# A lone front half of a mixture layer reordered as a wavefront over quarters, and another order of issue in the gating steps

## The diff under test

In the gating, SLOTS is issued as two calls, one for each half b. TensorE issues XNT of the pair after the next and CT of the next between the halves, and DT behind them; ScalarE takes the squares of half 0 first, then comb, xnT, disp, then the squares of half 1; VectorE writes yn of half 1 one pair later. In the experts, ALONE becomes a written-out list in which the four quarters are interleaved, with banks of their own for the slots (0, 1), the inner slots (2, 3, one pair for all quarters where there were two in turn), their turns (4) and slots2 (1, 0); VectorE's inner step is cut into var and scale; the doubling of yk and both splits of w1 have their own places in the list; and the first of the two loads of yk for expert 0 has 4 tiles instead of 8. The other experts keep their orders and banks.

```diff
-        def SLOTS(i):
-            pe.wait_ge(d_exp, i + 1)
-            for b in two:
-                if i:
-                    pe.wait_ge(sl_y, 2 * (i - 1) + b + 1)
-                elif b == 0:
-                    pe.wait_ge(kv_ev, NI)
-                else:
-                    pe.wait_ge(y_g, 2 * NI)
-                for h in two:
-                    for r in two:
-                        for q in (2 * h, 2 * h + 1):
-                            rows = slice(32 * q, 32 * q + 32)
-                            ins = mm(slots(b, q), dT[i % 2][rows, 2 * b + r, :], xn[rows, 2 * i + b, r, :],
-                                     start=r == 0, stop=r == 1)
-                    if h == 0:
-                        ins.then_inc(sl_half, 1)
-                        pe.wait_ge(sl_half, 2 * i + b + 1)
-                ins.then_inc(sl_mm, 1)
+        def SLOTS(i, b):
+            if b == 0:
+                pe.wait_ge(d_exp, i + 1)
+            if i:
+                pe.wait_ge(sl_y, 2 * (i - 1) + b + 1)
+            elif b == 0:
+                pe.wait_ge(kv_ev, NI)
+            else:
+                pe.wait_ge(y_g, 2 * NI)
+            for h in two:
+                for r in two:
+                    for q in (2 * h, 2 * h + 1):
+                        rows = slice(32 * q, 32 * q + 32)
+                        ins = mm(slots(b, q), dT[i % 2][rows, 2 * b + r, :], xn[rows, 2 * i + b, r, :],
+                                 start=r == 0, stop=r == 1)
+                if h == 0:
+                    ins.then_inc(sl_half, 1)
+                    pe.wait_ge(sl_half, 2 * i + b + 1)
+            ins.then_inc(sl_mm, 1)
 
         XNT(0)
         LOG(0)
         LOGT(0)
+        XNT(1)
+        CT(0)
+        DT(0)
         for i in range(NI):
-            if i + 1 < NI:
-                XNT(i + 1)
-            CT(i)
-            DT(i)
             if i + 1 < NI:
                 LOG(i + 1)
                 LOGT(i + 1)
-            SLOTS(i)
+            SLOTS(i, 0)
+            if i + 2 < NI:
+                XNT(i + 2)
+            if i + 1 < NI:
+                CT(i + 1)
+            SLOTS(i, 1)
+            if i + 1 < NI:
+                DT(i + 1)
...
             if i + 1 < NI:
                 comb(i + 1)
                 disp(i + 1)
+            if i:
+                yn_(i - 1, 1)
             yn_(i, 0)
-            yn_(i, 1)
+        yn_(NI - 1, 1)
...
-        def gates(i):
+        def comb(i):
             act.wait_ge(cT_mm, i + 1)
             if i >= 2:
                 act.wait_ge(s_cT[i % 2], 16 * (i // 2))
...
             act.wait_ge(dT_mm, i + 1)
             if i >= 2:
...
         xnT_(0)
+        xnT_(1)
+        comb(0)
+        disp(0)
         for i in range(NI):
+            ss_(i, 0)
             if i + 1 < NI:
-                xnT_(i + 1)
-            gates(i)
-            ss_(i, 0)
+                comb(i + 1)
+            if i + 2 < NI:
+                xnT_(i + 2)
+            if i + 1 < NI:
+                disp(i + 1)
             ss_(i, 1)
...
-INNER = [("inner", 0), ("inner", 1), ("turn_inner", 0), ("turn_inner", 1), ("inner", 2), ("turn_inner", 2),
-         ("turn_inner", 3), ("inner", 3), ("turn_inner", 4), ("turn_inner", 5), ("turn_inner", 6), ("turn_inner", 7)]
-ALONE = [s for s in FRONT if s[0] == "turn_slots"] + INNER
-ALONE = ALONE + [s for s in FRONT if s not in ALONE] + [("turn_disp", 2), ("turn_disp", 3)] + SLOTS2[4:] + [("bias", 0)] + [("turn_comb", q) for q in range(TE // 4)]
+ALONE = [
+    ("turn_slots", 0), ("turn_slots", 1), ("means", 0), ("turn_slots", 2), ("turn_slots", 3), ("inner", 0), ("means", 1),
+    ("turn_slots", 4), ("var", 0), ("turn_slots", 5), ("scale", 0), ("inner", 1), ("turn_inner", 0), ("means", 2),
+    ("turn_inner", 1), ("var", 1), ("scale", 1), ("turn_slots", 6), ("turn_slots", 7), ("logits", 0), ("means", 3),
+    ("turn_inner", 2), ("inner", 2), ("turn_inner", 3), ("turn_logits", 0), ("exp", 0), ("var", 2), ("double", 0),
+    ("scale", 2), ("logits", 1), ("turn_inner", 4), ("inner", 3), ("sums", 0), ("turn_inner", 5), ("turn_logits", 1),
+    ("var", 3), ("logits", 2), ("turn_disp", 0), ("scale", 3), ("slots2", 0), ("turn_logits", 2), ("split", 0),
+    ("turn_inner", 6), ("turn_inner", 7), ("exp", 1), ("sums", 1), ("slots2", 1), ("logits", 3), ("exp", 2), ("sums", 2),
+    ("turn_disp", 1), ("split", 1), ("turn_logits", 3), ("slots2", 2), ("slots2", 3), ("exp", 3), ("sums", 3),
+    ("turn_disp", 2), ("slots2", 4), ("slots2", 5), ("turn_disp", 3), ("slots2", 6), ("slots2", 7), ("bias", 0),
+] + [("turn_comb", q) for q in range(TE // 4)]
...
-    INNER_BANKS = ((5, 6), (0, 1))
+    FIRST_TILES = 4
+
+    def slots_bank(k, i):
+        return i % 2 if k is None else 5 + i % 2
+
+    def inner_banks(k):
+        return (2, 3) if k is None else (5, 6)
+
+    def turn_inner_bank(k):
+        return 4 if k is None else 7
+
+    def slots2_bank(k, i):
+        return (1, 0)[i % 2] if k is None else S2_BANKS[i % 4]
...
-            for h in two:
-                tiles = slice(h * TE // 2, (h + 1) * TE // 2)
+            half = FIRST_TILES if isinstance(f, int) and f == 0 else TE // 2
+            for h, tiles in enumerate((slice(0, half), slice(half, TE))):
                 sp.dma_start(yk[:, tiles, 0:D], src[:, tiles, :]).then_inc(s_yk[h], 16)
...
-            if i == 4:
+            if i == (FIRST_TILES // 2 if k is None else 4):
                 pe.wait_ge(s_yk[1], 16 * f + 16)
...
                 pe.wait_ge(s_ws, 16 * f + 16)
-                pe.wait_ge(yT_ev, 8 * f + 8)
+                if k is not None:
+                    pe.wait_ge(yT_ev, 8 * f + 8)
             pe.wait_ge(mean, NR * f + r + 1)
-            if exists(NR * f + r - (2 if k is None else 1)):
-                pe.wait_ge(se_n, NR * f + r - (2 if k is None else 1) + 1)
+            if exists(NR * f + r - 1):
+                pe.wait_ge(se_n, NR * f + r)
...
                 pe.wait_ge(yk_dup, f + 1)
-            if i == 0:
-                if k is not None:
-                    pe.wait_ge(u_act, 16 * k + 15)
+            if k is None:
+                if i < 2:
+                    pe.wait_ge(yT_ev, 8 * f + 8)
+                else:
+                    pe.wait_ge(s2_lo, 2 * NQ * f + i - 1)
+            elif i == 0:
+                pe.wait_ge(u_act, 16 * k + 15)
             elif i < 3:
                 pe.wait_ge(d_sub, NQ * f + NQ)
             elif i == 3:
-                if k is not None:
-                    pe.wait_ge(u_act, 16 * k + 16)
...
+            else:
+                pe.wait_ge(s2_lo, 2 * NQ * f + 2 * NQ)
...
-        def inner(f, k, r):
+        def var(f, r):
             i = NR * f + r
-
             dve.wait_ge(se_sq, i + 1)
             if exists(i - 1):
                 dve.wait_ge(se_r, i)
             v.tensor_scalar(s_sv[:, :], s_ss[:, :], 1.0 / D, NS * 1e-6 / D, ALU.mult, ALU.add).then_inc(se_v, 1)
+
+        def scale(f, k, r):
+            i = NR * f + r
             dve.wait_ge(se_r, i + 1)
...
-            if i == 7:
-
-                for h in two:
-                    act.wait_ge(s_yk[h], 16 * f + 16)
-                f_(yk[:, :, D:D + DB], yk[:, :, P:D], ACT.Copy).then_inc(yk_dup, 1)
+            if i == 7 and k is not None:
+                double(f)
+
+        def double(f):
+            for h in two:
+                act.wait_ge(s_yk[h], 16 * f + 16)
+            f_(yk[:, :, D:D + DB], yk[:, :, P:D], ACT.Copy).then_inc(yk_dup, 1)
 
         def inner(f, k, r):
...
         def run(order, k, f):
-            if k is None:
-                split_w1(0, 0)
             for name, i in order:
                 if name == "turn_slots":
-                    turn_slots(f, i)
+                    turn_slots(f, k, i)
+                elif name == "double":
+                    double(f)
+                elif name == "split":
...
                 elif name == "bias":
-                    split_w1(f, 1)
+                    if k is not None:
+                        split_w1(f, 1)
...
```

More of the change, by code:

```diff
@@ L989, in gates, with disp @@
             f(cT[i % 2][:, :, :].rearrange("p b s -> p (b s)"), bank[2], ACT.Exp).then_inc(c_exp, 1)
+        def disp(i):
             act.wait_ge(dT_mm, i + 1)
@@ L1336, in _, with turn_slots @@
         mm, tr = nc.tensor.matmul, nc.tensor.transpose
-        def turn_slots(f, i):
+        def turn_slots(f, k, i):
             if i == 0:
@@ L1354, in turn_slots @@
                 for t in two:
-                    ins = tr(bank[5 + i % 2][0:F, (2 * c + t) * P:(2 * c + t + 1) * P], yk[:, 2 * i + t, c * F:(c + 1) * F], ident)
+                    ins = tr(bank[slots_bank(k, i)][0:F, (2 * c + t) * P:(2 * c + t + 1) * P], yk[:, 2 * i + t, c * F:(c + 1) * F], ident)
             ins.then_inc(yT_mm, 1)
@@ L1361, in inner, with turn_inner @@
                 pe.wait_ge(s_ws, 16 * f + 16)
-                pe.wait_ge(yT_ev, 8 * f + 8)
+                if k is not None:
+                    pe.wait_ge(yT_ev, 8 * f + 8)
             pe.wait_ge(mean, NR * f + r + 1)
```

(84 more changed lines are left out.)

## The program it belongs to

```python
xg = xn.reshape(b, G, g, d)
phi = _l2norm(slots1) * scale
logits1 = jnp.einsum('bGgd,esd->bGges', xg, phi)
disp1 = jax.nn.softmax(logits1, axis=2)
comb1 = jax.nn.softmax(logits1.reshape(b, G, g, E1 * S1), -1)
slots = jnp.einsum('bGgd,bGges->bGesd', xg, disp1)
yn = _l2norm(slots) * scale * gamma2[None, None, :, None, :]
means = yn.reshape(b, G, E1, m, ns, d).mean(axis=4)
se2 = jnp.einsum('bGkmd,kdf->bGkmf', means, w_slot2)
se2 = se2.reshape(b, G, E1, m, E2, d).transpose(0, 1, 2, 4, 3, 5)
se2 = _l2norm(se2) * scale
logits2 = jnp.einsum('bGksd,bGkemd->bGksem', yn, se2)
disp2 = jax.nn.softmax(logits2, axis=3)
comb2 = jax.nn.softmax(logits2.reshape(b, G, E1, S1, E2 * m), -1)
slots2 = jnp.einsum('bGksd,bGksem->bGkemd', yn, disp2)
u = jnp.einsum('bGkemd,kedh->bGkemh', slots2, w1) + b1[None, None, :, :, None, :]
v, gate = jnp.split(u, 2, axis=-1)
act = v * jax.nn.gelu(gate)
o = jnp.einsum('bGkemh,kehd->bGkemd', act, w2) + b2[None, None, :, :, None, :]
out2 = jnp.einsum('bGkpd,bGksp->bGksd', o.reshape(b, G, E1, E2 * m, d), comb2)
out = jnp.einsum('bGPd,bGgP->bGgd', out2.reshape(b, G, E1 * S1, d), comb1)
```

## Where the time went without the edit

| | us |
|---|---|
| median of 3 runs | 1568.01 (1565.11 to 1571.31) |
| the profiled execution | 1566.15 |
| its span in the profile | 1564.3 |
| TensorE busy (matmul) | 1346.8 (86%) |
| VectorE busy | 901.4 (58%) |
| ScalarE busy | 697.6 (45%) |
| GpSimd busy | 424.7 (27%) |

### Profiler output for the unedited kernel

One profiled execution on the slowest core, in us unless ns is written; L12 is line 12 of the kernel. 1 busy time (PEld: TensorE's weight loads), 2 busy tenths in 40 slices (PEclk: granted clock), 3 DMA queues, 4 the chain that ended last, 5 costly groups with the idle time before them and its releaser, 6 DMA issues. The chain is left out here.

```text
span 1564.3 us, 26795 instructions
## 1 busy us (share of the span) xinstructions
PE 1346.8 (86%) x9528; PEld 1079.4 (69%) x9528; DVE 901.4 (58%) x1847; ACT 697.6 (45%) x1480; POOL 424.7 (27%) x343
## 2 busy tenths in 40 slices
PE   4389999999888884689999999999999999999744
PEld 2266666666566662577888878878888788787633
DVE  7637777777765553554754656547546566473234
ACT  5365655556334443254544444545444445353100
POOL 3504433444432221122213232222222322222100
PEclk9999999999999996899999999999999999999977
DMA  2000000000012225033352532522525325236887
GB/s 38 0 1 22 22 22 11 22 22 22 21 71 108 109 109 174 0 84 82 88 156 73 153 98 71 166 80 80 164 73 157 93 67 166 80 89 204 235 270 255
DMA packets 150887, 146.95 MB, mean 94 GB/s; under 512 B 9553, under 2 KB 145842, under 8 KB 150802
## 3 DMA queue, kind: packets, MB, share of 16 engines
q1 hardware_dynamic: 146450, 139.53, 29.9%
q10 hardware_dynamic: 4352, 6.29, 1.1%
HBM read 91.26 MB, written 41.94 MB: 85 GB/s over the span
## 5 line engine op out<-in xcount | busy, mean ns | idle before, releaser
L1807 POOL TENSOR_TENSOR x_w1l<-x_w1r,x_w1h 128x1024 fp32r<-128x1024 f32 x64 | 152.0, 2375 | 388.6 <-ACT x_w1h L1708 388.6
L1768 ACT ACTIVATE x_gl<-pair,x_b1T 128x512 f32<-128x512 f32 x128 | 88.0, 687 | 250.7 <-PE pair L1467 249.6
L1640 DVE SCALAR_TENSOR_TENSOR x_av<-pair,x_b1T,x_gl 128x512 f32<-128x512 f32 x128 | 95.8, 750 | 158.4 <-ACT x_gl L1768 158.4
L1483 PE MATMUL pair<-x_w2r,x_av 128*128 128x192 f32 x1024 | 177.9, 327 | 6.9 <-DVE x_av L1640 6.3
L1483 PEld LDWEIGHTS pair<-x_w2r,x_av 128*128 128x128 f32 x1024 | 167.0, 190 | 15.1 <-DVE x_av L1640 8.0
L1463 PE MATMUL pair<-x_sAh,x_w1h 128*128 128x512 f32 x256 | 113.0, 441 | 9.9 <-POOL x_w1l L1807 7.0
L811 DVE RECIPROCAL a_rden<-a_den 96x512 f32<-96x512 f32 x32 | 107.0, 3343 | 2.7 <-ACT a_den L952 2.7
L1464 PE MATMUL pair<-x_sAl,x_w1h 128*128 128x512 f32 x256 | 100.5, 393 | 0.0
L1466 PE MATMUL pair<-x_sB,x_w1h 128*128 128x512 f32 x256 | 100.3, 392 | 0.0
L1465 PE MATMUL pair<-x_sAh,x_w1l 128*128 128x512 f32 x256 | 100.3, 392 | 0.0
L1467 PE MATMUL pair<-x_sB,x_w1l 128*128 128x512 f32 x256 | 100.2, 391 | 0.0
(11 more groups left out here) (212 smaller groups left out, 2980.8 us busy)
## 6 DMA issues: line engine op xcount, KB each, us to landing
x_w1r<-in_L_ffn_w SPq DMA_DIRECT2D x64, 256.0 KB, 3.2
x_w1r<-in_L_ffn_w SPq DMA_DIRECT2D x128, 128.0 KB, 3.1
yn_d<-a_qp SPq DMA_DIRECT2D x16, 768.0 KB, 3.4
arena<-yn_d SPq DMA_DIRECT2D x16, 768.0 KB, 6.7
x_w2r<-in_L_ffn_w SPq DMA_DIRECT2D x32, 384.0 KB, 3.3
x_oS<-x_os SPq DMA_DIRECT2D x128, 96.0 KB, 2.2
c_o2b<-o_d SPq DMA_DIRECT2D x16, 768.0 KB, 10.2
h_d<-a_h SPq DMA_DIRECT2D x16, 384.0 KB, 2.4
```

What stands on the lines that cost most here:

```text
L1483: ins = mm(out, av[:, (NHC * e + h) % (NHC + 2), cols], w2r[e % 2][:, h, :], start=h == 0, stop=h == NHC - 1)
L1640: v.scalar_tensor_tensor(av[:, n % (NHC + 2), :], bank[n % 2][:, :], b1T[:, c:c + 1], gl[n % 2][:, :], ALU.add, ALU.mult).then_inc(u_act, 1)
L1768: f_(gl[n % 2][:, :], bank[2 + n % 2][:, :], ACT.Gelu_apprx_tanh, bias=b1T[:, c:c + 1]).then_inc(u_gl, 1)
L1807: p.tensor_tensor(w1l[j % 2][:, :, :, :].rearrange("p a c n -> p (a c n)"), w1r[j % 2][:, :, :, :].rearrange("p a c n -> p (a c n)"), w1h[ ...
```

## Expected

The prediction took both stages to be bound by a serial chain that leaves TensorE waiting, not by the busiest engine. Gating 12 us plus front half 15 us gave 27 us off 1568: 1542 us predicted, range 1530 to 1556.

## On the chip

The kernel now needs 1.2% less time.

The kernel after takes 1548.08 us (median of 4 runs, 1545.89 to 1550.71) against 1567.26 for the kernel before (1565.11 to 1571.31). The ratio is 0.988, with a 95% interval of 0.9858 to 0.9901: about 19 us less. The profiled execution has a span of 1548.9 us against 1564.3.

What follows compares the result with a forecast made beforehand.

Steps and rivals of the forecast that it cites:

- ScalarE's split of w1 holds up the front half: Front half of expert 0: moving the split back and shrinking the first load frees 8.2 us or a little more.
- w_slot2 takes back about 3 us: Front half of expert 0: w_slot2, queued behind the rows, takes back about 3 us of the 8.2 us freed.
- The overlap of the quarters is worth 10 us: Front half of expert 0: overlapping one quarter's logits with the next's inner slots wins 10 of 19 idle us, despite shared banks.
- The gating falls to a period of 8.9 to 9.1 us: Gating: period per pair falls from 9.75 us, short of the 8.35 us floor as half 1 awaits yn; 12 us over 16 pairs.
- The strongest way to a slower kernel: Expert 0's front: wavefront queues wait on one another, TensorE clocks lower, front grows 20 us: 1576 us; slower given 0.03.

## Afterwards

### Why the prediction was right in its total and wrong in some of its steps

The main cause of the gain is the lone front half of expert 0. With its reorder alone (the gating as before) the kernel took 1549.88 us against 1564.58, a ratio of 0.9914 (0.9887 to 0.9941), about 13.5 us of 1567. The rest comes from the gating: with the new gating order alone it took 1560.36 us against 1567.28, ratio 0.996 (0.9937 to 0.9983), about 6.3 us. The forecast was 1542 us, and the kernel takes 1548.08. The forecast's terms were 12 us for the gating and 15 for the front half; they add up to 27, which would be 1541, where 19 were measured. The total lies in the stated range of 1530 to 1556 although the gating came to half of its term.

**ScalarE's split of w1 holds up the front half; moving it frees about 8 us.** Right. With nothing but the split moved and the first load cut to 4 of 16 tiles the kernel gained 6.7 us and its front half shrank from 85.6 to 78.4. With the wavefront in place and only the split put back first, the kernel took 1554.52 us, by the ratios 6.3 more than after, and the front half grew from 71.9 to 80.1. The row to read in before was ScalarE's first eviction at 617.13 us, while the turned slots had been on TensorE since 608.91.

**w_slot2 takes back about 3 us.** Too much. The first inner matmul after starts at 612.22 us, when the load of w_slot2 lands, but TensorE had turned slots until 611.80 and its idle time there is 0.42 us. VectorE had the means of the first quarter at 610.56, so that with w_slot2 on hand the inner slots could have begun 1.7 us earlier at the most. The early start was worth 6.3 to 6.7 us where the forecast came to a net 5.2; that difference is too small for the intervals to confirm.

**The overlap of the quarters is worth 10 us; with the early start, 15 us for the front half in all.** About right, 13.5 measured. The part that is left when the early start is taken out is 6 to 7 us (13.5 less the 6.7 of the early start alone; 12.5 gained with the split put back, less the gating's 6.3), a third below the 10 of the forecast; each of these differences is uncertain by some 4 us or more, so that 10 is not ruled out. The prediction was right that one shared pair of banks slows the chain of the inner slots: it began 11.4 us earlier and ended 1.5 us later, 30.9 us in place of 18.1, as the banks and the steps between make each quarter wait for the one before. What shrank is the way from its end to the first expert matmul, 43.7 to 27.3 us. Part of the slowness is the clock. The first two of the four inner matmul groups took 5.49 and 4.51 us after, the last two 2.75 each; the granted clock was 0.53 between 603 and 620 us, near its lower level of 1.2 GHz, as TensorE came out of the wait for the loads, and 0.72 between 620 and 626. "TensorE: Matmul & The Clock Gate" of the Trainium skill (Part 1) names these two levels, half and full, and the lengths 5.49 and 2.75 agree with them.

**The gating falls to a period of 8.9 to 9.1 us, 12 us in all.** This is the step that missed most: the period is 9.23 and the gain about 6.3 us, half of the forecast. The forecast took 8.35 us of TensorE work per pair from its busy time and held it for a floor that the new order would approach, with a wait of the second half of the slots for VectorE's yn as the only toll. The wait for ScalarE did vanish, and the wait for VectorE never came within the steady pairs: TensorE is busy 98.6% of the gating after. But the work itself grew. The slots of one pair took 2.93 us from start to start when both halves were issued back to back, and 1.85 us for each half, 3.7 together, when turns stood between them. The 8.35 us had the second part of half 0 and the first part of half 1 running side by side on different rows of the array, 16 weight loads in 0.66 us, and the change took away that neighbour. The forecast also took the gain of a pair times 16. The measured 0.52 us times 16 is 8.3, and the end of the gating, where the last pair's two halves stand apart at a granted clock of 0.62 (580 to 600 us), takes 11.1 us from the start of these slots to the last store in place of 9.1, and so gives 2 of them back.

With both halves issued back to back again, the slots still took 3.54 us, because VectorE wrote yn of the last pair's half 1 too late for half 1 to start alongside: the same 16 loads took 1.33 us. The period was 8.95 us at the full clock, which by itself would be worth about 4.5 us (0.28 over 16 pairs, an estimate), but in the profiled execution the clock fell within the gating and lengthened its pairs by 6.5 us in all, and the kernel took 1551.69 us. With that yn also moved ahead of the dispatch gate's step the loads took 0.66 us again, the slots 2.93, the period 8.33, and the kernel 1532.68 us against 1564.58, ratio 0.9798 (0.9777 to 0.9819). So a period near the 8.35 us was within reach, but only for an order that keeps the halves together and has VectorE's yn ready for the second. "TensorEngine Tiling (Array Packing)" of the Trainium skill (Key Properties) says that different tiles of the array can load weights and multiply in parallel, and that a change of tiling mode drains the engine. The rows agree with the first. As to the second, the order after changes from 32-row to full-height matmuls twice per pair instead of once; the slots took 3.7 us with two changes and 3.54 with one change and no overlap in the middle, and the periods 9.23 and 8.95. So the second change costs 0.28 us per pair at the most, and the lost overlap 0.6 (3.54 against 2.93).

**The strongest way to a slower kernel, a wavefront whose queues wait on one another at the lower clock.** It did not happen: from 620 us to the first expert matmul the front half ran at a granted clock of 0.97, against 0.86 in before, and its length fell from 85.6 to 71.9 us. A part of its mechanism is in the rows all the same: the first two inner groups took 4.5 us more together than the last two, at the lower clock in whole or in part.

### What to carry to other kernels

Before a reorder puts one piece of TensorE work between two others, look at whether the two overlapped: 16 small-row loads in the time of 8 are the sign, and their busy time is then a floor only while they stay neighbours. When a stage comes to 98% busy and is still above its floor, compare the length of each group from start to start, not its idle time. And in a stage that runs alone at the start of a block, look first at what an in-order engine has queued ahead of the first work on the chain; here one misplaced step, ScalarE's split of w1, was worth as much (6.3 us) as the whole interleaving of the quarters (6 to 7 us).

### What the runs showed of the hardware

The same instructions ran at different clocks in different executions. Between 430 and 450 us, where TensorE comes out of the end of the attention block, the granted clock was 0.83, 0.66 and 0.91 in the executions of before, of after and of the kernel with the new gating order alone, with the same TensorE work up to the first turn of the comb gate, and the logits in their second layout (LOGT) there took 2.37, 3.62 and 1.88 us. The turn came at 442.75, 445.73 and 441.77 us, which moves all later marks by up to 4 us between profiled executions. More unexpectedly, the clock can also fall within a stage that is nearly full: with both halves of the slots issued together and TensorE busy 98.6% of 480 to 580 us, the mean granted clock there was 0.93 (0.71 between 530 and 540 us), and single pairs took up to 12.2 us in place of 8.95. The kernel with yn moved as well held 1.00 from 450 to 550 us. Why the one fell and the other did not is left open.
